# Batch stage of an audio tower: solutions in 64-column tiles, transposed by pairs, ranks one batch later, outputs copied ahead of turned rows

## The chip, the cores and the metric

One core of a Trainium2 chip. The metric is the device time of one execution in microseconds. The engines are TensorE (PE in the rows, its weight loads PEld), VectorE (DVE), ScalarE (ACT), GpSimd (POOL) and SyncE (SP, which only issues transfers here). TensorE's clock has two levels, 1.2 GHz and 2.4 GHz; the granted clock is given as a share of the higher.

## The reference

`x` is (8, 64, 750). A convolution makes `h` of (8, 750, 128); two layers of attention and experts follow, each added to `h`. The change lies in the second attention, a delta rule with 8 heads of 16, and in the hash that sends the rows to experts:

```python
def step(S, inp):
    qt, kt, vt, bt = inp
    pred = jnp.einsum('bhk,bhkv->bhv', kt, S)
    S = S + jnp.einsum('bhk,bhv->bhkv', kt, bt * (vt - pred))
    o = jnp.einsum('bhk,bhkv->bhv', qt, S)
    return (S, o)
...
yn = (y - mu) * jax.lax.rsqrt(var + EPS) * ln_g + ln_b
h = h + yn @ Wo
x = _layernorm(h)
scores = x @ W_hash.T                      # 2 of the hashes are used
buckets = jnp.mod(jnp.floor(scores * 8.0).astype(jnp.int32), 64)
pos = jnp.sum((jnp.cumsum(oh, axis=0) - 1) * oh, axis=1)   # rank of a row in its expert
valid = pos < C                            # C = 235 slots for each of 64 experts
```

## The kernel before

The program is one stage after the other. Two stages matter here.

**Solution stage** (`delta_rule`). The 750 steps of a sequence are cut into 75 chunks of C = 10, solved in order for all 8 batches at once. GpSimd copies keys and values of a chunk into `kv`, TensorE subtracts what the state predicts, VectorE solves the triangular system, TensorE adds the update to the state, ScalarE takes the state over. GpSimd copies a chunk's solutions u to `u_all` (`keep_u`, L1425), which is the place of `v_all`; VectorE waits for that copy three chunks later (`u_kept`). Every sixth chunk the state is kept in `snaps`.

**Batch stage** (`finish`). A batch's 750 steps are one tile of 30 columns and twelve of 60, in NG = 7 groups: the first tile alone, then pairs. For a group TensorE makes state products (L1728), dots of keys and queries (L1713) into four PSUM banks, VectorE masks these (L1941), TensorE weighs the solutions with them (L1740) into the outputs. The solutions must lie with steps on partitions, so u is turned: a product with the identity for each 64-column tile (`u_turned`, L1698), copied by ScalarE (`u_kept`, L1850).

The engines run the same loop over turns, seven groups a turn. Turn b works on three batches: the dots of batch b, the outputs of p = b - 1 (o turned L1755, statistics L1952, projection L1764, residual L1969, layer norm, shift L1981, rows L1885), the hash of pp = b - 2 (rows turned L1777, kept as `xT` L1871, scores L1786, `chosen` L1987, `marked`, `counted`, rank products L1794, `ranked` L2021, `placed` L2028 to L2039). Then GpSimd sends the rows by indirect transfer to their experts' slots (L1677), 12 transfers a batch, three buffers (`FRESH`). PSUM bank TURNED is shared by the turnings of u, o and x and by the projection; bank SIDE by the second half of x, the scores and the ranks. The order on each engine is the program's. ScalarE's in a turn, before:

```python
if last:
    o_kept(p)
if follows:
    masked_queries(b + 1)
...
if last:
    normalized(p)
    x_kept(p, 0)
    x_kept(p, 1)
    second_rows(p)
```

Of the kernel before, what the change touches and what calls it, by code (L numbers as in the profile page):

```python
# [20 lines left out]
B, CIN, L = 8, 64, 750  # L21
# [1313 lines left out]
TURNS = (NCH - RING) // (2 * RING)  # L1335


def delta_rule(nc, io, k_all, v_all, snaps, k_rows_dram, coef_dram, psum, ident):

    u_all = v_all  # L1340

    with Memory(nc, "delta") as m:
# [23 lines left out]
        snap_kept = m.sem("snap_kept")  # L1366
# [12 lines left out]
        def chunks(eng, body):  # L1379


            for u in range(RING):
                body(u, u, u == 0, 0, 0, 1, u % 2, None)
            with eng.Fori(0, TURNS) as i:
                for k in range(2):
                    for u in range(RING):
                        body(2 * RING * i + (RING * (k + 1) + u), u, False, 2 * i + (k + 1), 1 - k, i + (k + 1),
                             (RING * (k + 1) + u) % 2, i if k == 0 and u == 0 else None)

        with nc.Block() as block:  # L1390
            @block.sync
            def _(sp):
# [3 lines left out]
                def body(c, u, first, turn, half, uses, bank, tile):  # L1396
# [15 lines left out]
            def _(pool):  # L1412
                def body(c, u, first, turn, half, uses, bank, tile):
# [4 lines left out]
                    if not first:  # L1418
                        keep_u(c - 1, (u - 1) % RING)

                def keep_u(c, u):
# [6 lines left out]
                keep_u(NCH - 1, RING - 1)  # L1428

            @block.tensor  # L1430
            def _(pe):
# [39 lines left out]
                def body(c, u, first, turn, half, uses, bank, tile):  # L1471
# [9 lines left out]
            def _(act):  # L1481
# [25 lines left out]
                def body(c, u, first, turn, half, uses, bank, tile):  # L1507
# [16 lines left out]
            def _(dve):  # L1524
# [6 lines left out]
                def body(c, u, first, turn, k_half, uses, bank, tile):  # L1531
# [59 lines left out]
def finish(nc, io, h, stats, mean, rstd, k_all, q_all, u_all, snaps, weights, slots_dram, banks, psum, ident, ones):  # L1591

    TURNED, SIDE = 7, 4
    with Memory(nc, "finish") as m:
# [36 lines left out]
                 "xT_psum xT_ready score_psum prior_ready rank_psum rank_taken slots_ready setup_chain chain")  # L1631
# [15 lines left out]
        def filled(g, r, i):  # L1647

            lo, n = TILES[i]
            return lo, 64 if r == 0 else n  # L1650

        with nc.Block() as block:
# [32 lines left out]
            def _(pe):  # L1685
# [3 lines left out]
                def u_turned(b, part):  # L1689

                    if part == 0 and b > 1:
                        pe.wait_ge(s["z_taken"], 2 * (b - 1))
                    elif part == 1:
                        pe.wait_ge(s["um_ready"], NG * b + 4)
                    for g in range(4 * part, min(NG, 4 * part + 4)):
                        for r, i in PAIRS_OF_TILES[g]:
                            lo, n = filled(g, r, i)
                            mm = nc.tensor.matmul(psum[TURNED][r:r + n, (g % 4) * D:(g % 4 + 1) * D],  # L1698
                                                  u_all[:, b, lo:lo + n], ident[:], start=True, stop=True)
                    mm.then_inc(s["uT_psum"], 1)  # L1700

                def dots(b, g):
# [5 lines left out]
                    for r, i in PAIRS_OF_TILES[g]:  # L1708
                        lo, n = TILES[i]
                        lo, into = filled(g, r, i)  # L1710
                        for w in range(4):
                            part = slice(32 * w, 32 * w + 32)
                            mm = nc.tensor.matmul(psum[w][r:r + into, 0:2 * n].rearrange("p (a t) -> p a t", a=2),  # L1713
                                                  k_all[part, b, lo:lo + into], qm[part, b % 2, :, lo:lo + n],
# [16 lines left out]
                def weigh(b, g):  # L1731
# [3 lines left out]
                    for a in range(2):  # L1735
                        for r, i in PAIRS_OF_TILES[g]:
                            lo, n = TILES[i]
                            for w in range(4):
                                c0 = 32 * w + F * (1 - a)
                                mm = nc.tensor.matmul(o_bank(i)[32 * w:32 * w + 32, o_column(i):o_column(i) + n],  # L1740
                                                      um[r:r + STEP, b % 2, g, a, c0:c0 + 32], pm[r:r + STEP, g % 2, w, a, 0:n],
# [3 lines left out]
                def o_turned(p, part):  # L1745

                    if part == 0:
                        pe.wait_ge(s["oT_ready"], 3 * p + 3)
                        pe.wait_ge(s["um_ready"], NG * min(p + 2, B))
                        if p > 0:  # L1750
                            pe.wait_ge(s["xT_ready"], 2 * p - 1)
                    else:
                        pe.wait_ge(s["o_taken"], 2 * p + 1)
# [667 lines left out]
```

## Time and profile before

| | us |
|---|---|
| median of 3 runs (1948.89 to 1956.69) | 1949.94 |
| profiled execution, its own time | 1947.17 |
| its span | 1945.3 |
| solution stage, 1026 to 1353 | 327 |
| batch stage, 1353 to 1643.5 | 290.5 |

The profile is of one execution. A timeline row gives the start, the time to the end of the last of the merged instructions, engine, line and operation, and in brackets how long the engine stood idle before it and what released it. Times are counted from the start of the span.

### The profile page before, as it was taken

What the parts mean: (1) busy time and instruction counts of PE and PEld (TensorE: products, weight loads), DVE (VectorE), ACT (ScalarE), POOL (GpSimd) and SP (SyncE); (2) the same over time, 40 slices, a digit from 0 to 9 for tenths busy, and PEclk for the clock granted to TensorE, in tenths of its full rate; (3) what the DMA queues carried; (4) which work ended last, traced back from release to release, by engine and by line L of the source; (5) the groups of instructions that cost most, each with busy time, mean ns of one, the idle gap of its engine ahead of it and who ended that gap; (6) DMA issues with size and microseconds to landing.
All of it is one profiled execution on the core that took longest, in us unless ns stands there. A gap on an engine that the chain in (4) does not pass through costs nothing. (4 is left out here: it accounts for less than half of the span.)

```text
span 1945.3 us, 57261 instructions
## 1 busy us (share of the span) xinstructions
PE 1421.3 (73%) x17960; PEld 970.8 (50%) x17960; DVE 1006.1 (52%) x4272; ACT 934.5 (48%) x2423; POOL 422.0 (22%) x575
## 2 busy tenths in 40 slices
PE   8655399999999634765656899998777751799990
PEld 4334133433334323542325777776555540699990
DVE  1388222222222326666986899997466661233333
ACT  1144388888888421445332444444322210577870
POOL 0032100000000100004541111112035355255551
PEclk9765699999999756987765555555665655799995
DMA  3012433223331070112343333322001012967747
GB/s 75 4 48 95 101 49 49 41 32 46 47 47 24 18 283 7 32 32 92 161 192 97 86 86 86 80 75 66 3 18 32 24 31 55 282 204 209 210 137 196
DMA packets 152215, 167.83 MB, mean 86 GB/s; under 512 B 47855, under 2 KB 128957, under 8 KB 150206
## 3 DMA queue, kind: packets, MB, share of 16 engines
q1 hardware_dynamic: 132390, 133.98, 26.0%
q0 software_dynamic: 13504, 26.54, 4.2%
q10 hardware_dynamic: 6232, 6.14, 1.2%
q8 instruction: 53, 0.87, 0.2%
q14 instruction: 36, 0.29, 0.1%
HBM read 101.67 MB, written 66.53 MB: 86 GB/s over the span
## 5 line engine op out<-in xcount | busy, mean ns | idle before, releaser
L668 ACT ACTIVATE att_e<-tower_banks,att_guard 125x750 f32<-125x750 f32 x384 | 339.5, 886 | 76.3 <-PE tower_banks L565 72.1
L565 PE MATMUL tower_banks<-att_piece_b,att_piece_a 96*125 96x375 bf16 x768 | 203.4, 352 | 25.9 <-DMA att_piece_b<-head_pieces 9.7
L590 PE MATMUL tower_banks<-att_e,att_values 125*32 125x187 f32 (+2 forms) x2816 | 198.9, 356 | 14.8 <-DVEq L733 14.6
L2140 POOL DMA_INDIRECT result_rows<-experts_y,experts_index x128 | 128.1, 1001 | 133.1 <-DVE experts_y L2263 110.7
L1677 POOL DMA_INDIRECT slot_rows<-finish_rows,finish_slot_in x96 | 115.3, 1201 | 166.4 <-ACT finish_rows L1891 107.9
L565 PEld LDWEIGHTS tower_banks<-att_piece_b,att_piece_a 96*125 96x125 bf16 x768 | 82.2, 139 | 130.3 <-ACT att_e L668 99.1
L729 DVE COPY att_values<-attention_values_n 125x64 f32 (+1 forms) x96 | 18.8, 195 | 244.5 <-ACT att_e L668 227.2
L1223 POOL TENSOR_TENSOR coef_products<-delta_values_k_all 128x675 f32 (+8 forms) x72 | 76.4, 1076 | 250.4 <-PEq L1231 187.1
L1455 PE MATMUL tower_banks<-delta_kv,delta_state 32*32 32x10 f32 x4800 | 112.1, 204 | 23.3 <-ACT delta_state L1501 9.3
L2218 ACT ACTIVATE experts_inner<-tower_banks,routing_b 128x240 f32<-128x240 f32 x256 | 105.8, 462 | 46.2 <-PE tower_banks L2173 46.0
L2173 PE MATMUL tower_banks<-experts_xT,experts_w_chunks 128*128 128x240 f32 x512 | 117.8, 374 | 13.4 <-issue 12.6
L1237 PE MATMUL tower_banks<-coef_products,tower_block_sum 128*128 128x504 f32 (+5 forms) x192 | 81.8, 580 | 62.0 <-ACTq L1275 45.7
L1501 ACT ACTIVATE delta_state<-tower_banks,delta_masks 128x32 f32<-128x32 f32 x596 | 122.5, 291 | 2.2 <-PE tower_banks L1466 2.2
L1491 ACT ACTIVATE delta_coupling<-tower_banks 128x20 f32<-128x20 f32 x150 | 31.1, 207 | 192.5 <-DVE delta_prod L1552 192.5
L2181 PE MATMUL tower_banks<-routing_w,experts_inner 128*120 128x128 f32 x1024 | 122.2, 273 | 0.0
L1455 PEld LDWEIGHTS tower_banks<-delta_kv,delta_state 32*32 32x32 f32 x4800 | 97.2, 144 | 42.7 <-issue 33.6
L2181 PEld LDWEIGHTS tower_banks<-routing_w,experts_inner 128*120 128x120 f32 x1024 | 116.3, 183 | 0.0
L590 PEld LDWEIGHTS tower_banks<-att_e,att_values 125*32 125x32 f32 x2816 | 56.4, 108 | 106.9 <-issue 103.1
L1466 PE MATMUL tower_banks<-delta_u_rows,delta_k_rows 26*32 26x64 f32 x2400 | 98.6, 307 | 8.9 <-DVE delta_u_rows L1563 4.8
L819 POOL MEMSET expert_of_batch_zeros<- 128x2580 f32 x1 | 2.3, 2253 | 473.2 <-POOLq L63 473.2
L2173 PEld LDWEIGHTS tower_banks<-experts_xT,experts_w_chunks 128*128 128x128 f32 x512 | 94.4, 195 | 19.5 <-issue 13.0
L2210 ACT ACTIVATE experts_w_chunks<-routing_w 128x512 f32<-128x512 f32 x64 | 72.0, 1126 | 58.2 <-DMA routing_b<-moe_b 57.1
(259 smaller groups left out, 2710.6 us busy)
## 6 DMA issues: line engine op xcount, KB each, us to landing
routing_w<-moe_w SPq DMA_DIRECT2D x128, 256.0 KB
chunk_coefficients<-coef_out SPq DMA_DIRECT2D x8, 2812.5 KB, 8.3
delta_coef<-chunk_coefficients SPq DMA_DIRECT2D x25, 900.0 KB, 5.2
delta_k_rows<-key_rows SPq DMA_DIRECT2D x600, 5.0 KB
head_pieces<-heads_pieces SPq DMA_DIRECT2D x8, 1125.0 KB, 5.3
att_piece_a<-head_pieces SPq DMA_DIRECT2D x96, 93.8 KB
att_piece_b<-head_pieces SPq DMA_DIRECT2D x96, 93.8 KB
slot_rows<-expert_of_batch_zeros POOLq DMA_DIRECT2D x6, 1290.0 KB, 12.2
```

The source lines that it names most:

```text
L565: mm = nc.tensor.matmul(psum[2 * (q % 2) + half][0:TT, 0:HALF], piece_a[:, g, q, j * TT:(j + 1) * TT], piece_b[:, g, q, half * HALF:(half ...
L590: mm = nc.tensor.matmul(psum[4 + half][32 * q:32 * q + 32, lo:hi], values[0:TT, s % EBUFS, q, :, :].rearrange("p a f -> p (a f)"), e[0:TT, ...
L668: nc.scalar.activation(e[0:TT, s % EBUFS, q, :].rearrange("p (a t) -> p a t", a=2), psum_banks[0:TT, 2 * (q % 2):2 * (q % 2) + 2, 0:HALF], ...
L1237: nc.tensor.matmul(psum[n % RING][:, 0:(hi - lo) * width], block_sum[:], products[:, d % 3, lo * width:hi * width], start=True, stop=True) ...
L1455: mm = nc.tensor.matmul(psum[2 * x + bank][rows, C * b:C * (b + 1)], state[rows, b, :], kv[rows, u, b, 0:C], start=False, stop=True, skip_ ...
L1466: mm = nc.tensor.matmul(state_bank(x, part)[32 * w:32 * w + 32, :], k_rows[rows, u, x * BS // 2 + part, :], u_rows[rows, u, x, part, 0:64] ...
L1501: ins = nc.scalar.activation(state[:, lo:lo + BS // 2, F * head:F * head + F], state_bank(x, part).rearrange("p (b k) -> p b k", k=32)[:, ...
L1677: nc.gpsimd.indirect_dma_start(slots_dram, bass.IndirectOffsetOnAxis(slot_in[0:TT, b % FRESH, a, t:t + 1], 0), rows[0:TT, b % FRESH, a, t, ...
L2140: nc.gpsimd.indirect_dma_start(pairs_dram, bass.IndirectOffsetOnAxis(index[0:HP, u, k:k + 1], 0), y[0:HP, u, k, :], None, bounds_check=B * ...
L2173: nc.tensor.matmul(psum[j][:, 0:SLOTS], w1_chunks[:, u % 2, j, :], xT[:, u % 2, :], start=True, stop=True).then_inc(s["inner_psum"], 1)
L2181: mm = nc.tensor.matmul(psum[6 + u % 2][0:HP, k * D:(k + 1) * D], inner[:, u % 2, j, k * HP:(k + 1) * HP], w2[:, u, j, :], start=(j == 0), ...
L2218: nc.scalar.activation(inner[:, u % 2, j, :], psum[j][:, 0:SLOTS], ACT.Gelu, bias=b1[:, bass.ds(e, 1), j:j + 1].rearrange("p o j -> p (o j ...
```

## The change

The solutions get a tensor of their own, `u_all` of 64 x 13 columns a batch: a tile of 60 stands in 64 columns behind a margin of 2, the first 30 steps behind a margin of 32, and GpSimd fills the margins with zeros before the solution stage. Two tiles are 128 columns and are turned by one transposition; the keys of the dots are read from 2 columns earlier, so that rows and solutions stand on the same partitions, and the first tile's dots are made in two parts. In the batch stage the second half of x and the scores move one turn later on TensorE, ahead of the turning of o; ScalarE copies o before it keeps xT and copies the second rows; VectorE does `chosen`, `marked` and `counted` one or more groups later and `ranked` and `placed` a turn later; the second projection goes to bank SIDE.

```diff
+MARGIN = (64 - 2 * RING * C) // 2
+FIRST = MARGIN + RING * C
+PADDED = 64 * (TURNS + 1)
...
                 def keep_u(c, u, column):
-                    nc.gpsimd.tensor_copy(u_all[:, :, bass.ds(c * C, C)], u_pad[:, u, :, 0:C]).then_inc(u_kept, 1)
+                    nc.gpsimd.tensor_copy(u_all[:, :, bass.ds(column, C)], u_pad[:, u, :, 0:C]).then_inc(u_kept, 1)
+                pads.add(nc.gpsimd.memset(tiles[:, :, :, 0:MARGIN], 0.0))
+                pads.add(nc.gpsimd.memset(tiles[:, :, :, MARGIN + 2 * RING * C:64], 0.0))
+                pads.add(nc.gpsimd.memset(u_all[:, :, MARGIN:FIRST], 0.0))
+                pads.settle()
...
+        def keys(r, i):
             lo, n = TILES[i]
+            if i == 0:
+                return [(lo, 0, FIRST), (lo, FIRST, n)]
+            return [(lo - MARGIN, r, 64 if r == 0 else MARGIN + n)]
...
                 def u_turned(b, part):
-                        for r, i in PAIRS_OF_TILES[g]:
-                            lo, n = filled(g, r, i)
-                            mm = nc.tensor.matmul(psum[TURNED][r:r + n, (g % 4) * D:(g % 4 + 1) * D],
-                                                  u_all[:, b, lo:lo + n], ident[:], start=True, stop=True)
+                        lo, n = (0, 64) if g == 0 else (64 * PAIRS_OF_TILES[g][0][1], 128)
+                        mm = nc.tensor.transpose(psum[TURNED][0:n, (g % 4) * D:(g % 4 + 1) * D], u_all[:, b, lo:lo + n], ident[:])
                 def projected(p, part):
-                    if part == 1:
-                        pe.wait_ge(s["z_taken"], 2 * p + 1)
+                    if part == 1 and p > 0:
+                        pe.wait_ge(s["score_taken"], p)
                 def scores(p):
-                    pe.wait_ge(s["xT_ready"], 2 * p + 2)
+                        pe.wait_ge(s["rank_taken"], p)
                     for t in range(NT):
+                        if t == HALF_TILES:
+                            pe.wait_ge(s["xT_ready"], 2 * p + 2)
                 def ranks(p):
                     pe.wait_ge(s["prior_ready"], p + 1)
+                    pe.wait_ge(s["z_taken"], 2 * min(p + 2, B))
...
@@ TensorE's turn @@
+                        if g == 0 and older:
+                            x_turned(pp, 1)
+                            scores(pp)
                         if g == 0 and last:
                             o_turned(p, 0)
-                        if g == 0 and older:
-                            scores(pp)
-                        if g == 3 and older:
-                            ranks(pp)
+                        if g == 6 and older:
+                            ranks(pp)
                         if g == 6 and last:
                             x_turned(p, 0)
-                            x_turned(p, 1)
@@ ScalarE's turn @@
                     if last:
                         o_kept(p)
+                    if older:
+                        x_kept(pp, 0)
+                        x_kept(pp, 1)
+                        second_rows(pp)
                     if follows:
                         masked_queries(b + 1)
...
                         normalized(p)
-                        x_kept(p, 0)
-                        x_kept(p, 1)
-                        second_rows(p)
@@ VectorE's turn, now B + 3 of them @@
-                        if g == 0 and older:
+                        if g == 0 and oldest:
+                            ranked(old)
+                            placed(old)
+                        if g == 1 and last:
+                            o_statistics(p, 0)
+                        if g == 1 and older:
                             chosen(pp)
-                        if g == 1 and last:
-                            o_statistics(p, 0)
-                        if g == 1 and older:
-                            marked(pp)
...
                         if g == 2 and older:
-                            counted(pp)
+                            marked(pp)
...
+                        if g == 5 and older:
+                            counted(pp)
                         if g == 5 and last:
                             inverse_root(p, 1)
                             shifted(p)
-                        if g == 5 and older:
-                            ranked(pp)
-                        if g == 6 and older:
-                            placed(pp)
```

## Rows read from the trace of the kernel before

**Rows 1.** Windows: start and end, length, busy time by engine, clock, DMA.
```profile
1026.00:1353.00 327.00, 290.36 (x7516) 238.04 (x7517) 285.88 (x2103) 142.44 (x758) 52.15 (x224) 0.50 0.31 80
1353.00:1391.90 38.90, 29.23 (x886) 20.93 (x886) 16.90 (x62) 11.08 (x30) 3.93 (x3) 0.72 0.04 9
...
1478.50:1483.50 5.00, 4.97 (x82) 3.83 (x84) 3.59 (x17) 0.00 (x0) 0.00 (x0) 0.50 0.06 13
1483.50:1486.10 2.60, 2.51 (x84) 1.76 (x81) 1.55 (x7) 0.89 (x6) 0.00 (x0) 0.98 0.00 0
```

**Rows 2.** VectorE's timeline: start of the shift (L1981) of batches 0, 1, 2, 6, 7.
```profile
1391.90 0.17 DVE L1981 SCALAR_TENSOR_TENSOR finish_shift<-tower_mean,tower_rstd 125x6 f32<-125x6 f32 x1
...
1424.22 0.17 DVE L1981 SCALAR_TENSOR_TENSOR finish_shift<-tower_mean,tower_rstd 125x6 f32<-125x6 f32 x1
...
1454.68 0.17 DVE L1981 SCALAR_TENSOR_TENSOR finish_shift<-tower_mean,tower_rstd 125x6 f32<-125x6 f32 x1
...
1576.46 0.17 DVE L1981 SCALAR_TENSOR_TENSOR finish_shift<-tower_mean,tower_rstd 125x6 f32<-125x6 f32 x1
...
1602.40 0.17 DVE L1981 SCALAR_TENSOR_TENSOR finish_shift<-tower_mean,tower_rstd 125x6 f32<-125x6 f32 x1
```

**Rows 3.** VectorE's timeline, turn 3 and the start of turn 4.
```profile
1435.15 0.17 DVE L1987 TENSOR_SCALAR finish_score<-tower_banks 125x12 f32<-125x12 f32 x1 [6.14 <-PE tower_banks L1786]
...
1437.18 0.66 DVE L1941 TENSOR_TENSOR finish_pm<-tower_banks,finish_causal 124x480 f32<-124x480 f32 x1
...
1448.45 0.87 DVE L1969 SCALAR_TENSOR_TENSOR tower_h<-tower_banks,tower_rstd,tower_h 125x128 f32<-125x128 f32 x3 [0.98 <-PE tower_banks L1764]
...
1453.65 0.19 DVE L1962 RECIPROCAL tower_rstd<-finish_tmp 125x6 f32<-125x6 f32 x1 [1.13 <-ACT finish_tmp L1877]
...
1455.00 1.02 DVE L2021 TENSOR_TENSOR finish_product<-tower_banks,finish_hot 125x384 f32<-125x384 f32 x2
...
1458.68 0.17 DVE L2039 CAST finish_slot_in<-finish_place 125x12 int32<-125x12 f32 x1
```

**Rows 4.** TensorE's timeline in turn 4, half level but for the end.
```profile
1457.05 0.48 PE L1713 MATMUL tower_banks<-finish_qm,delta_values_k_all 32*64 32x60 f32 x8 [2.33 <-DVE finish_pm L1941]
...
1458.04 1.51 PE L1777 MATMUL tower_banks<-tower_ident,finish_rows 125*128 125x125 f32 x6
1461.67 0.62 PE L1728 MATMUL tower_banks<-delta_values_q_all,delta_values_snaps 32*32 32x60 f32 x16 [2.11 <-ACT finish_oT L1864]
...
1463.21 1.00 PE L1755 MATMUL tower_banks<-tower_ident,finish_oT 128*125 128x128 f32 x3
1464.01 2.52 PE L1786 MATMUL tower_banks<-finish_w_hash,finish_xT 128*125 128x2 f32 x12
...
1479.94 0.52 PE L1794 MATMUL tower_banks<-finish_both,finish_earlier 125*125 125x384 bf16 x1
...
1482.47 1.62 PE L1698 MATMUL tower_banks<-tower_ident,delta_values_v_all 128*64 128x128 f32 x14
```

**Rows 5.** ScalarE's timeline at the same place.
```profile
1455.26 2.41 ACT L1885 ACTIVATE finish_rows<-tower_h,finish_shift,tower_rstd 125x128 f32<-125x128 f32 x6
1458.96 1.11 ACT L1871 ACTIVATE finish_xT<-tower_banks 128x375 f32<-128x375 f32 x2 [1.30 <-PE tower_banks L1777]
...
1461.13 0.48 ACT L1864 ACTIVATE finish_oT<-tower_banks 128x360 f32<-128x360 f32 x1
```

**Rows 6.** GpSimd's timeline: first and last of the last 24 transfers.
```profile
1606.99 1.19 POOL L1677 DMA_INDIRECT slot_rows<-finish_rows,finish_slot_in  x1 [7.37 <-DVEq L2040]
...
1642.26 1.19 POOL L1677 DMA_INDIRECT slot_rows<-finish_rows,finish_slot_in  x1 [0.30 <-issue]
```

**Rows 7.** Solution stage: VectorE's start, waits 1060 to 1340; GpSimd's large fill.
```profile
1032.31 0.32 DVE L1552 TENSOR_TENSOR delta_prod<-delta_coef,tower_banks 128x50 f32<-128x50 f32 x2 [3.95 <-DMA delta_coef<-chunk_coefficients]
...
DVE delta_prod L1552 <- POOL delta_values_v_all L1425: 3.1, 6, 0.5
...
L1665 POOL MEMSET finish_um<- x1: 3464/3464/3464, 1354.6 to 1354.6; 128x4032 f32 x1
```

More of the change, by code:

```diff
@@ L11 @@
 from concourse import mybir
+from itertools import product as both_loops
 from contextlib import ExitStack
@@ L1394, in _, with body @@
                 sp.wait_ge(zeroed, 2)
-                def body(c, u, first, turn, half, uses, bank, tile):
+                def body(c, u, first, turn, half, uses, bank, tile, behind):
                     if u == 0:
@@ L1412, in _, with body @@
             def _(pool):
-                def body(c, u, first, turn, half, uses, bank, tile):
+                def body(c, u, first, turn, half, uses, bank, tile, behind):
                     if not isinstance(c, int):
@@ L1469, in add_updates, with body @@
                         mm.then_inc(s_psum[x], 1)
-                def body(c, u, first, turn, half, uses, bank, tile):
+                def body(c, u, first, turn, half, uses, bank, tile, behind):
                     residuals(c, u, 0, bank)
@@ L1505, in new_state, with body @@
                         ins.then_inc(s_ready[x], 1)
-                def body(c, u, first, turn, half, uses, bank, tile):
+                def body(c, u, first, turn, half, uses, bank, tile, behind):
                     keep_rest(c, 0, bank)
@@ L1529, in _, with body @@
                 dve.sem_inc(coef_free, 2)
-                def body(c, u, first, turn, k_half, uses, bank, tile):
+                def body(c, u, first, turn, k_half, uses, bank, tile, behind):
                     for x in range(STREAMS):
@@ L1709, in dots @@
                         lo, n = TILES[i]
-                        lo, into = filled(g, r, i)
-                        for w in range(4):
+                        for (start, into, rows_in), w in both_loops(keys(r, i), range(4)):
                             part = slice(32 * w, 32 * w + 32)
-                            mm = nc.tensor.matmul(psum[w][r:r + into, 0:2 * n].rearrange("p (a t) -> p a t", a=2),
-                                                  k_all[part, b, lo:lo + into], qm[part, b % 2, :, lo:lo + n],
+                            mm = nc.tensor.matmul(psum[w][into:into + rows_in, 0:2 * n].rearrange("p (a t) -> p a t", a=2),
+                                                  k_all[part, b, start:start + rows_in], qm[part, b % 2, :, lo:lo + n],
                                                   start=True, stop=True)
@@ L2040, in placed @@
                     dve.sem_inc(s["slots_ready"], 1)
-                for turn in range(B + 2):
-                    b, p, pp = turn, turn - 1, turn - 2
-                    now, last, older = b < B, 0 <= p < B, 0 <= pp < B
+                for turn in range(B + 3):
+                    b, p, pp, old = turn, turn - 1, turn - 2, turn - 3
+                    now, last, older, oldest = b < B, 0 <= p < B, 0 <= pp < B, 0 <= old < B
                     for g in range(NG):
```

82 lines of the change are left out of this document (45 added, 37 removed).

## The prediction

> **What bounds the kernel now.** I read the times first (median 1949.94 us; the profiled execution took 1947.17, its span is 1945.3), then the page's chain of waits. It ends in the last loads of the combining stage and says nothing of the batch stage, so I went to the windows. The batch stage runs from 1353.0 to 1643.5 us. In the solution stage ahead of it TensorE is busy for 290 of 327 us at the half level of its clock; in the batch stage's first 39 us the mean granted clock is 0.72 [rows 1]. No engine is full in the batch stage, so its length must come from waits.
>
> VectorE's timeline shows the turns. I cut them at the start S of the shift (L1981), the last thing a batch p needs before its rows are normalized: S of batches 0, 1, 2, 6 and 7 is in [rows 2]. Turn 2 lasts 32.3 us, turns 3 to 7 on average (1576.46 - 1424.22) / 5 = 30.45, turn 8 25.9.
>
> Inside turn 3 VectorE stands still in three places [rows 3]: 6.14 us ahead of `chosen` (L1987, for the hash scores), 0.98 ahead of the second residual (L1969, for the second projection) and 1.13 ahead of the second inverse root (L1962, for ScalarE's root, itself queued behind `u_kept`). From S to the start of `chosen` is stretch A: 1435.15 - 1424.22 = 10.9 us. From there to the next S is stretch B: 1454.68 - 1435.15 = 19.5 us, VectorE's own work but for the two smaller waits.
>
> What fills A is seen on ScalarE and TensorE [rows 4, 5], here one turn later: six rows normalized, six turned, `x_kept` twice, `second_rows`, the outputs copied; only then can TensorE run the state products, which waited 2.11 us for that copy, then the dots, the weighing, the turning of o and the scores (2.5 us). So a turn is a ring: shift, rows, xT, copy of o, scores, `chosen`, VectorE's work, shift.
>
> GpSimd issues a batch's 12 row transfers about 1.5 us apart, 18 us in all. At the end batch 6's begin at 1606.99, after 7.37 us of idleness, and the 24 of batches 6 and 7 run without a break to 1643.5 [rows 6]. The end of the stage therefore stands where batch 6's slots are ready.
>
> **The change, part by part.**
>
> *The head of a turn (A).* `x_kept` and `second_rows` go behind `o_kept`; the second half of x is turned in the next turn, and the scores stand ahead of the turning of o. I walk it from S = 0 at the half level, with the durations of [rows 4, 5]. ScalarE: rows from 0.25 to 2.7, copy of o to 3.5. TensorE: after the last mask of the old batch (1.05) the first dots to 1.7, weighing to 2.3, the two rank products (0.52 us and as much again, overlapping) to 3.1, first half of x turned (half of 1.51) to 3.9, state products, dots and weighing (1461.67 to 1463.21: 1.54) to 5.4, second half of x to 6.2, scores to 8.7, turning of o (1.00) to 9.7. The first half of xT is kept by 4.4 and needed at 5.4; the second by 6.9, needed at 7.4. VectorE meanwhile: first mask to 2.2, `ranked` from 3.2 to 4.4, `placed` to 6.6 (the two with a mask between them go from 1455.00 to 1458.85 in [rows 3]), second mask to 7.2. It then waits 2.5 us for the turned o. So A, which now ends at o's statistics, takes 9.7 us.
>
> *VectorE's work (B).* `ranked` and `placed` were ahead of `chosen`, in its wait, and still are ahead of B. The mask between `chosen` and the statistics (0.58 to the next start, [rows 3]) leaves B for A. The second projection goes to another bank and no longer waits for the first residual: 0.98 goes; TensorE, walked on, has it ready 0.2 us after VectorE asks. `counted` now stands between the second variance and the second root: the 1.13 go under its 1.7 us of work. B = 19.5 - 0.6 - 1.0 - 1.1 + 0.2 = 17.0. A turn is 26.7 us in place of 30.45; five turns (3 to 7) save 18.7.
>
> *Turn 2* starts its rows 1.5 us late, as TensorE's last turning of u is late in turn 1: 28.2 in place of 32.3, 4.1 saved. *Turn 8* has no masks, so the 0.6 isn't saved there; nor does it have first dots: I take 3.3. After it `ranked` and `placed` of batch 6 follow the shift as before, so the transfers move by the same sum. Batch 5's transfers begin at about 7.5 in turn 8 and end at 26; batch 6's are due at 27, so they don't hold them up.
>
> *Turning the solutions.* 26 products of 128 columns (two for each 64-column tile) become 7 transpositions. The first 14 took 1.62 us, the three transpositions of o 1.00 [rows 4]; four should take 1.1, three 0.8, with bounds of 0.5 and 1.6. In steady turns this is beside VectorE's work and worth nothing; in turns 0 and 1, where TensorE leads, it is worth 2 us.
>
> *The first dots* become two products a quarter instead of one: 16 instructions for 8. The 8 took 0.48 us; the 16 state products of the same shape, 32 x 32 by 60 columns, 0.62 [rows 4]. I take +0.14 a turn (it is in the 1.7), between 0 and 0.48, the same instructions once more. The Trainium skill, page "TensorEngine Tiling (Array Packing)", section "Instruction Overhead", speaks against this split: about 60 cycles for each matmul, so that cutting a small dimension gains nothing. At 1.2 GHz that is an estimated 50 ns each, 0.8 us for the 16, and the sum would lose 0.2 us a turn, 1.5 in all; the row with 39 ns each stands nearer.
>
> *Pads.* Three fills of 208, 208 and 240 elements in front of GpSimd's first copies in the solution stage. By the large fill (3464 ns for 4032 elements) 0.6 us in all; should a strided one cost five times that, 3. VectorE's first instruction there waits 3.95 us for a coefficient load, until 1032.31 [rows 7], and hides either; without that cover it would be a single 0.6 to 3. The copies of the solutions get another stride and address; VectorE waited for them 6 times, 3.1 us in all [rows 7]. I take 0.
>
> *The rest.* Masks and copies on two or four more partitions: the same columns, 0. Slots come 3 us later in the turn, so GpSimd's 12 transfers end 26 us after they did their turn's start; their buffers are needed a full turn later. SP's queue has nothing in this stretch. `ranks` moves from the fourth step to the seventh: its bank is free once the second residual is read (20.8), long before.
>
> *Turns 0 and 1* lie at the full level for a part now [rows 1]. In turn 4 the clock rose from 0.50 to 0.98 at 1483.5, in the turning of u [rows 1, 4]; whether seven transpositions raise it no row shows. Walked at the half level, the shift of batch 0 comes 1.9 us later than now; at today's levels 1.5 earlier. The solution stage, small products at 0.50 throughout, is the nearest row, so I take +1.9.
>
> **Sum:** -18.7 - 4.1 - 3.3 + 1.9 = -24.2 us. That is 1923 beside the profiled execution's 1947.2. This execution lies 2.8 below the median of the runs; from the median I forecast 1925.7.
>
> **Rivals.**
> 1. *The clock rises.* With TensorE's pauses of 2.1 to 2.5 us gone, a turn is denser, and the level could stay full. At the full level A ends at 7.6, where VectorE is the bound: 2 us less in six turns, and turns 0 and 1 give 3.4 back: -40, 1910. For it: in the dense end of each present turn the level rises. Against: it rises in the very products that go, and 290 busy us of 327 in the solution stage never raised it.
> 2. *A new wait takes the old one's place.* TensorE now stands at the second half of x until ScalarE has kept the first, with o's turning queued behind the scores, and the scores wait for `rank_taken`, hence for VectorE. If these hand-overs cost 2.3 us more than walked, A is 12.0, longer than now, and only a part of B's gain is left: 24.2 - 7 x 2.3 = 8, 1942. For it: six hand-overs in 9.7 us. Against: each has 0.5 us or more to spare in the walk.
> 3. *Slower: the solution copies come late.* GpSimd's copy to the padded tile, with a new address each chunk, holds VectorE's next chunk but two. From 0.34 us more on each of 72 chunks the whole gain is gone (24.2 / 72); at 0.5 the kernel takes 1962. For it: the copies already are the last to come 6 times. Against: GpSimd is busy for only 52 of that stage's 327 us [rows 1].
>
> **How the numbers follow.** 0.5% (9.7 us) is about what a measurement can tell from no change. The forecast has 0.62; its own range, with the two clocks of turns 0 and 1, the dots' bounds and the tail, is 1917 to 1934. Rival 1 has 0.20, rival 2 0.13, rival 3 0.05. The range reaches to the middle of rival 1 and leaves out most of rivals 2 and 3: 1908 to 1938. Faster than 1940: the forecast, rival 1 and half of rival 2, 0.88; the same 0.07; slower 0.05.
>
> **What would show it.** In the profile after: S to S of 26 to 27.5 us in turns 3 to 7; no wait ahead of `chosen`, one of about 2.5 us ahead of the first statistics of o, for the turned o; no wait at the second root; the second residual within 0.3 us. The copy of o ends 3.5 us after S (now 6.9). The solution stage keeps its 327 us. A granted clock above 0.65 in turns 3 to 7 speaks for rival 1, a wait at the scores or at `ranked` on TensorE for rival 2, VectorE waiting for GpSimd ahead of 1353 for rival 3. The forecast is wrong if VectorE idles more than 4 us in a turn.

## The result, and the profile after

| | before | after |
|---|---|---|
| median of the runs (range), us | 1949.4 (1944.5 to 1956.7), 4 runs | 1919.8 (1913.7 to 1922.4), 4 runs |
| ratio, 95% interval | | 0.984 (0.980 to 0.988) |
| profiled execution: own time, span | 1947.2, 1945.3 | 1922.4, 1920.6 |
| batch stage: first product of TensorE to the end of the last transfer | 285.2 | 254.6 |
| its head: first product to S of batch 0 | 33.7 | 30.8 |
| turn 2; turns 3 to 7, mean; turn 8 | 32.3; 30.45; 25.9 | 27.2; 26.44; 23.4 |

The kernel became 1.6% faster. The spans differ by 24.7 us, the batch stages by 30.6: in the profiled execution of after, the stages ahead ran 5.6 us longer (GpSimd's first instruction of the solution stage is at 1032.1, that of before at 1026.5), which no edit touches. So all that follows is read inside the batch stage. One thing about the change itself: the scores stay in their turn and only move ahead of the turning of o; what moves one turn later is the second half of x.

Windows of the kernel after: the solution stage; the head; turns 3, 5, 6 and 7, cut at S. The columns are those of [rows 1].

```profile
1032.20:1359.20 327.00, 290.95 (x7532) 238.46 (x7532) 285.71 (x2103) 141.96 (x758) 53.24 (x228) 0.50 0.31 80
...
1363.98:1394.79 30.81, 25.14 (x838) 17.30 (x838) 16.51 (x60) 9.34 (x28) 0.20 (x1) 0.78 0.03 7
...
1421.99:1448.97 26.98, 22.98 (x461) 16.61 (x461) 19.89 (x77) 7.99 (x23) 14.66 (x13) 0.50 0.13 31
...
1476.35:1503.00 26.65, 21.90 (x461) 15.97 (x461) 19.58 (x78) 8.33 (x25) 14.51 (x13) 0.56 0.14 32
1503.00:1529.65 26.65, 22.97 (x461) 16.60 (x461) 19.57 (x77) 8.18 (x25) 14.50 (x13) 0.50 0.14 32
1529.65:1554.21 24.56, 18.83 (x454) 13.46 (x454) 19.28 (x78) 5.51 (x16) 13.83 (x12) 0.57 0.13 30
```

The solution stage keeps its 327 us. TensorE is now busy for 23 us of a turn's 27, at the half level. Turn 7 is 2.1 us shorter than turn 6, with another clock. Turn 5 has nearly the same mean level as turn 7 and is no shorter than turn 6; the last section says why.

VectorE's timeline of after: S of batches 0, 1, 2, 6 and 7 (now L2000), and within turn 4 what was marked in [rows 3].

```profile
1394.79 0.17 DVE L2000 SCALAR_TENSOR_TENSOR finish_shift<-tower_mean,tower_rstd 125x6 f32<-125x6 f32 x1
1421.99 0.17 DVE L2000 SCALAR_TENSOR_TENSOR finish_shift<-tower_mean,tower_rstd 125x6 f32<-125x6 f32 x1
...
1448.97 0.17 DVE L2000 SCALAR_TENSOR_TENSOR finish_shift<-tower_mean,tower_rstd 125x6 f32<-125x6 f32 x1
...
1451.38 0.40 DVE L1960 TENSOR_TENSOR finish_pm<-tower_banks,finish_causal 62x240 f32<-62x240 f32 x1 [1.37 <-PE tower_banks L1753]
...
1458.22 0.69 DVE L1971 BATCH_NORM_STATS2 tower_stats<-tower_banks 125x6 f32<-125x128 f32 x3 [2.06 <-PE tower_banks L1769]
1459.06 0.17 DVE L2006 TENSOR_SCALAR finish_score<-tower_banks 125x12 f32<-125x12 f32 x1
...
1469.27 0.87 DVE L1988 SCALAR_TENSOR_TENSOR tower_h<-tower_banks,tower_rstd,tower_h 125x128 f32<-125x128 f32 x3 [0.28 <-PE tower_banks L1778]
...
1475.32 0.19 DVE L1981 RECIPROCAL tower_rstd<-finish_tmp 125x6 f32<-125x6 f32 x1
...
1554.21 0.17 DVE L2000 SCALAR_TENSOR_TENSOR finish_shift<-tower_mean,tower_rstd 125x6 f32<-125x6 f32 x1
1577.61 0.17 DVE L2000 SCALAR_TENSOR_TENSOR finish_shift<-tower_mean,tower_rstd 125x6 f32<-125x6 f32 x1
```

No wait stands ahead of `chosen` (L2006), 0.28 us ahead of the second residual (0.98 in [rows 3]), none ahead of the second inverse root (L1981, 1.13 before). The longest wait of a turn stands ahead of o's statistics (L1971): 2.06 us. Another, of 1.37 us, stands earlier in A, ahead of the batch's first mask (L1960). Stretch A, from S to those statistics, is 1458.22 - 1448.97 = 9.25 us, stretch B 1476.35 - 1458.22 = 18.13 here and 17.41 in turns 5 and 6.

TensorE's timeline of after, turn 0 and turn 4 ([rows 4] is the same place before).

```profile
1376.46 1.01 PE L1713 MATMUL tower_banks<-tower_ident,delta_values_u_all 128*64 128x128 f32 x4
...
1450.16 0.45 PE L1726 MATMUL tower_banks<-finish_qm,delta_values_k_all 32*32 32x60 f32 x16 [1.65 <-DVE finish_pm L1960]
1450.55 0.65 PE L1753 MATMUL tower_banks<-finish_pm,finish_um 62*32 62x60 f32 x32
...
1457.20 0.98 PE L1769 MATMUL tower_banks<-tower_ident,finish_oT 128*125 128x128 f32 x3
```

And ScalarE's at the start of turn 4, against [rows 5].

```profile
1448.55 0.61 ACT L1867 ACTIVATE finish_um<-tower_banks 128x128 f32<-128x128 f32 x3 [2.69 <-PE tower_banks L1713]
1449.23 2.42 ACT L1902 ACTIVATE finish_rows<-tower_h,finish_shift,tower_rstd 125x128 f32<-125x128 f32 x6
...
1451.98 0.45 ACT L1881 ACTIVATE finish_oT<-tower_banks 128x360 f32<-128x360 f32 x1
```

The rows start 0.26 us after S, the copy of o ends 3.46 after it, and from the first dots until o is turned TensorE has no wait shown. A is TensorE's own order there.

### The profile page after: what moved, and what is told of

Its sections match the earlier page's. It is cut to its first block and busy times, and to the rows that moved or that the text cites. A ratio compares the mean times of both kernels' runs of the same rounds, so it can differ in the third digit from the quotient of the medians.

```text
span 1920.6 us, 57168 instructions
## 1 busy us (share of the span) xinstructions
PE 1414.4 (74%) x17872; PEld 961.2 (50%) x17872; DVE 1008.5 (53%) x4272; ACT 934.4 (49%) x2423; POOL 423.1 (22%) x578
## 5 line engine op out<-in xcount | busy, mean ns | idle before, releaser
L591 PE MATMUL tower_banks<-att_e,att_values 125*32 125x187 f32 (+2 forms) x2816 | 197.3, 353 | 14.8 <-DVEq L734 14.6
L730 DVE COPY att_values<-attention_values_n 125x64 f32 (+1 forms) x96 | 18.7, 195 | 242.6 <-ACT att_e L669 221.7
```

Of the source, the lines that this page charges most:

```text
L591: mm = nc.tensor.matmul(psum[4 + half][32 * q:32 * q + 32, lo:hi], values[0:TT, s % EBUFS, q, :, :].rearrange("p a f -> p (a f)"), e[0:TT, ...
```

## The experiments

Stage and head are those of the table above; all but the medians come from one profile each. Executions of one kernel lie up to 1.4% apart, more than most edits here are worth, so the turns decide, compared at the same level of the clock.

| run | median, us | stage | head | turn 2 | turns 3 to 7, mean |
|---|---|---|---|---|---|
| u by products | 1926.2 | 262.6 | 34.9 | 27.6 | 27.14 |
| order alone, on before | 1935.3 | 270.3 | 34.1 | 29.6 | 28.25 |
| second bank undone | 1929.3 | 260.8 | 33.7 | 27.4 | 26.77 |
| counted early | 1928.0 | 262.5 | 34.1 | 26.6 | 27.47 |
| o before scores | 1925.3 | 265.9 | 31.2 | 28.4 | 28.11 |
| products and counted early | 1924.4 (one run) | 262.4 | 34.7 | 27.0 | 27.26 |
| spare transpositions | 1916.5 | 253.9 | 30.6 | 27.0 | 26.38 |
| after again | 1914.9 | 256.7 | 30.7 | 27.2 | 26.87 |
| scores in two halves | 1922.1 | 262.1 | 33.4 | 27.8 | 27.30 |
| order undone, on after | 1938.6 | 276.7 | 32.9 | 30.6 | 29.76 |

The kernel before had 1947.3 beside the first four, 1948.3 beside the next four, 1947.4 beside the last two.

**ScalarE's order, from both sides.** On the kernel before, ScalarE's order alone:

```diff
                     if last:
                         o_kept(p)
+                    if older:
+                        x_kept(pp, 0)
+                        x_kept(pp, 1)
+                        second_rows(pp)
...
                         normalized(p)
-                        x_kept(p, 0)
-                        x_kept(p, 1)
-                        second_rows(p)
```

> The kernel before with ScalarE's order alone changed: the outputs are kept in front of the x_kept copies and the second rows, which move one turn later on ScalarE with everything that hangs on them; solution tiles, turning of u and the banks stay as before. My theory: the stretch from S to the scores loses the 2.1 us that the state products waited for the kept outputs, less what the rank products now do in between; the waits ahead of the second residual (0.98) and of the second root (1.13) stay; turns of 28.4 to 29.0 us in place of 30.45, 7 turns, 10 to 14 us in all, 1936 to 1940. Rival: the gain comes from the tiles and the shorter turning of u, the order alone gives nothing: 1947 to 1951, turns of 30.4.

Turns of 28.25 us, 2.2 less than before; the ratio to before is 0.994 (0.990 to 0.998), and the stage is 14.9 us shorter, half of the whole change's 30.6. The wait ahead of the second residual stays at 0.98; that ahead of the second root stays in turns 2 and 5 (1.07, 0.80) and is 0.33 or less in the others.

On the kernel after, the order alone undone:

```diff
-                    if older:
-                        x_kept(pp, 0)
-                        x_kept(pp, 1)
-                        second_rows(pp)
...
                         normalized(p)
+                        x_kept(p, 0)
+                        x_kept(p, 1)
+                        second_rows(p)
...
-                            x_turned(pp, 1)
                             scores(pp)
...
                             x_turned(p, 0)
+                            x_turned(p, 1)
```

> The changed kernel with ScalarE's order alone undone: both halves of x are turned and kept and the second rows copied behind the normalized rows, ahead of the next batch's outputs, as before; tiles, transpositions, banks and VectorE's order stay. My theory: the order is the larger half of the gain, and the state products wait again until the outputs are kept about 7 us after S: o's statistics start 10.8 to 11.8 us after S in place of 9.25, turns of 28.5 to 29.5 us, 12 to 16 us in all, 1927 to 1935. Rival: with the scores ahead of the turning of o and the shorter turnings the order no longer matters; turns of 26.7 to 27.4, 1915 to 1922.

TensorE's timeline of this kernel, turn 4 (S at 1449.87): the state products.

```profile
1457.12 0.62 PE L1741 MATMUL tower_banks<-delta_values_q_all,delta_values_snaps 32*32 32x60 f32 x16 [2.11 <-ACT finish_oT L1881]
```

The wait of [rows 4] is back, 2.11 us again. A is 12.37 in turns 3 to 7, 3.1 us more than 9.25, and the turns 5 to 7 are 29.6, 2.95 more than the 26.65 of the changed kernel at the half level. So some 3 us a turn hang on this order: more than predicted, and nothing for the rival.

**The turning of u.** One product with the identity in place of each transposition:

```diff
-                        mm = nc.tensor.transpose(psum[TURNED][0:n, ...], u_all[:, b, lo:lo + n], ident[:])
+                        mm = nc.tensor.matmul(psum[TURNED][0:n, ...], u_all[:, b, lo:lo + n], ident[:],
+                                              start=True, stop=True)
```

> The changed kernel with one thing undone: a pair of solution tiles is turned by two instructions of TensorE (a product with the identity, 14 instructions for the two pieces of a batch) and not by one transposition (7). Tiles, copies and order stay. My theory: in the steady turns the turning of u lies beside VectorE's work, so turns 3 to 7 stay at 26.4 us on average (26.1 to 26.9); turns 0 and 1 lose up to 1 us; the kernel takes 1920 to 1922. Rival: TensorE's fewer instructions are a part of the gain: each of the 8 turns loses the 0.9 us by which the turning grows, turns of 27.3 us, 1927 in all.

The head lost 4.1 us against the first profile (at a mean level of 0.74, where that had 0.78) and the steady turns about 0.45 in A (9.67 to 9.83 in turns 3 to 6, at 9.25 before this edit); my theory missed both. ScalarE's timeline around S at 1463.12 shows the second.

```profile
1463.43 0.61 ACT L1868 ACTIVATE finish_um<-tower_banks 128x128 f32<-128x128 f32 x3 [2.25 <-PE tower_banks L1713]
1463.92 2.41 ACT L1903 ACTIVATE finish_rows<-tower_h,finish_shift,tower_rstd 125x128 f32<-125x128 f32 x6
```

The second piece of u is kept after S instead of before it, and the rows of the batch, queued behind it, start 0.80 us after S in place of 0.26. So turning u isn't beside everything: its end and S race for ScalarE.

**The second root.** `counted` back behind `marked`:

```diff
                             marked(pp)
+                            counted(pp)
...
-                        if g == 5 and older:
-                            counted(pp)
```

> The changed kernel with counted put back behind marked, so that nothing stands between the second variance and the second inverse root. The step as predicted: counted covers the root, so 0.9 to 1.1 us of wait return ahead of the second root, turns 3 to 7 of 27.4 us, 7 us in all, 1927. Rival: the root waited because ScalarE stood behind the turned solutions, and these now come earlier; without counted in front VectorE asks 1.65 us earlier, at about the time the root is ready, the wait is 0 to 0.3, turns of 26.4 to 26.7, 1920 to 1922.

The root's wait did not return in turns 3 to 7, so the step as predicted is not what happened. Yet the turn got 0.7 us longer, in A (9.88; B 17.48 in turn 6). VectorE's and ScalarE's timelines, turn 4 (S at 1451.76):

```profile
1461.64 0.69 DVE L1971 BATCH_NORM_STATS2 tower_stats<-tower_banks 125x6 f32<-125x128 f32 x3 [2.69 <-PE tower_banks L1769]
```

```profile
1452.23 0.61 ACT L1867 ACTIVATE finish_um<-tower_banks 128x128 f32<-128x128 f32 x3 [1.99 <-PE tower_banks L1713]
1452.72 2.41 ACT L1902 ACTIVATE finish_rows<-tower_h,finish_shift,tower_rstd 125x128 f32<-125x128 f32 x6
```

It is the same race: without `counted` between the last mask and S, S comes sooner after that mask, u's second piece is kept behind S, and the rows start 0.96 us after it. `counted` gives TensorE and ScalarE 1.65 us to finish with u.

With both undone (the diffs of these two runs together):

> Both edits of the first and the fourth run together: the solutions turned by 14 products, and counted behind marked. The first run had products and a late counted, the fourth transpositions and an early counted, and neither waited at the second root. Theory: either alone is enough to cover the root, so with both undone the wait is back, 0.5 to 1.0 us ahead of the second inverse root, turns of 27.5 to 28.2. Rival: the root waited in the kernel before for another reason (the order on ScalarE); no wait, turns of 27.2 to 27.6.

VectorE's timeline and TensorE's, turn 5 of this kernel:

```profile
1501.33 0.18 DVE L1982 RECIPROCAL tower_rstd<-finish_tmp 125x6 f32<-125x6 f32 x1
```

```profile
1499.01 1.30 PE L1713 MATMUL tower_banks<-tower_ident,delta_values_u_all 128*64 128x128 f32 x8
```

No wait even so, in any of turns 3 to 7. But here the eight products took 1.30 to 1.55 us, mostly at the full level, where the run with products alone had 2.15 to 2.27 at the half level. So this run does not put the old state back. The traces of the others show what the wait follows.

ScalarE takes the root only after it has kept the first piece of u, so the root hangs on the first turning of u. TensorE's and VectorE's timelines of the run with the order alone, turns 3 and 5:

```profile
1450.65 1.13 PE L1698 MATMUL tower_banks<-tower_ident,delta_values_v_all 128*64 128x128 f32 x14
...
1507.65 1.63 PE L1698 MATMUL tower_banks<-tower_ident,delta_values_v_all 128*64 128x128 f32 x14
```

```profile
1452.71 0.19 DVE L1963 RECIPROCAL tower_rstd<-finish_tmp 125x6 f32<-125x6 f32 x1 [0.29 <-ACT finish_tmp L1877]
...
1510.21 0.19 DVE L1963 RECIPROCAL tower_rstd<-finish_tmp 125x6 f32<-125x6 f32 x1 [0.80 <-ACT finish_tmp L1877]
```

A turning of 1.13 us leaves a wait of 0.29, one of 1.63 a wait of 0.80. In the nine places where before and this run wait for the turning (turns 2 to 6, and 2, 3, 5 and 6), the wait is its length less 0.83 to 0.84 us. By that, four transpositions at the half level (1.06 us) would still leave 0.2. The rest is the start. In those nine places the turning starts 0.9 us before the second variance is done; in the changed kernel and in both runs with products it starts 1.5 us or more before. The two rank products, which took 0.77 us from start to the next start in before (1448.21 to 1448.98), now stand behind it. The new bank is not the reason: with it undone, the turning starts 1.5 us before as well.

So the wait of 1.13 us went by about 0.9 of shorter turning and 0.6 of earlier start. In the changed kernel `counted` has nothing left to cover. In the run with products alone it has: there the root comes 0.6 to 0.8 us after VectorE's last mask, while `counted` still runs. No run moved the rank products alone; their share is read from the rows.

**The second bank.**

```diff
-                    if part == 1 and p > 0:
-                        pe.wait_ge(s["score_taken"], p)
+                    if part == 1:
+                        pe.wait_ge(s["z_taken"], 2 * p + 1)
...
-                        mm = nc.tensor.matmul(third(SIDE if part else TURNED, t, D)[0:TT], ...
+                        mm = nc.tensor.matmul(third(TURNED, t, D)[0:TT], ...
```

With the bank go two waits on TensorE: the turning of u waits again for both residuals of the batch whose outputs are in work, and the turning of x for the second.

> The changed kernel with the second projection put back into the bank of the first, where it waits for the first residual, as before. My theory: a wait of 0.7 to 1.0 us returns ahead of the second residual of each turn, turns 3 to 7 last 27.1 to 27.4 us in place of 26.44, the kernel gains 5 to 8 us in length, 1925 to 1928. Rival: with the outputs ready earlier the projection is no longer what VectorE waits for; the wait is 0.3 us as in the changed kernel, turns of 26.4, 1920.

VectorE's timeline, turn 6:

```profile
1515.54 0.87 DVE L1988 SCALAR_TENSOR_TENSOR tower_h<-tower_banks,tower_rstd,tower_h 125x128 f32<-125x128 f32 x3 [0.99 <-PE tower_banks L1778]
```

In turns at the half level A is 9.25 as in the changed kernel, B 18.06 in place of 17.41, the turn 27.3 in place of 26.65. The mean of its turns, 26.77, hides that, since turns 3 and 5 had the full level in a part of A (mean 0.69 and 0.63; A 7.35 and 7.85). The step holds: 0.65 us a turn.

**The clock.** Transpositions of the identity in TensorE's pauses. They write columns 360 to 488 of the bank in which the even tiles of o are summed, and disturb the sums there; only the time is read.

```diff
+                def spare(n):
+                    for _ in range(n):
+                        nc.tensor.transpose(psum[6][:, 360:488], ident[:], ident[:])
+
+                spare(14)
                 pe.wait_ge(s["wg_ready"], 1)
...
                                 from_state(b, g + 1)
+                                if g == 5:
+                                    spare(3)
                                 dots(b, g + 1)
...
                             u_turned(b + 1, 1)
+                            spare(4)
```

> The changed kernel with transpositions of the identity added to columns that nobody reads: 14 in TensorE's idle time ahead of the batch stage, 3 ahead of the last dots of a batch and 4 behind the second turning of u, where TensorE waits for VectorE's masks 1.25 and 1.65 us. They compute nothing that is used. Theory: the granted clock is what separates a head of a turn of 9.24 us (half level) from one of 7.4 (full level, turn 7), and full transpositions in the pauses lift it: the level at the head of turns 3 to 7 goes to 1.0 in most of them, turns of 24.6 to 25.2, and the first shift comes 27 to 30 us after the stage's first product in place of 30.8; 1905 to 1912. Rival: the level at the head stays 0.5, the spare transpositions are only in the way: turns of 26.9 to 27.5, 1920 to 1925.

Windows of this kernel around S at 1440.39:

```profile
1436.00:1440.40 4.40, 3.06 (x76) 1.96 (x74) 3.55 (x21) 1.46 (x8) 2.09 (x3) 0.93 0.16 40
1440.40:1442.00 1.60, 0.42 (x35) 0.36 (x43) 0.82 (x2) 1.35 (x4) 0.00 (x0) 1.00 0.00 0
1442.00:1443.00 1.00, 0.76 (x34) 0.33 (x23) 0.50 (x2) 1.00 (x4) 0.00 (x0) 1.00 0.09 16
1443.00:1449.60 6.60, 6.34 (x77) 5.26 (x81) 3.42 (x11) 4.11 (x9) 2.20 (x2) 0.53 0.05 11
```

They did lift the level, to 0.93 and 1.00 at the end of turn 3, but it fell to the half at 1443, after a pause of 2.0 us and one of 0.36, and there the long chain of A began. A stayed at 9.2 in turns 3 to 6, the head at 30.6; the kernel's 1916.5 beside 1914.9 for the changed kernel on the same chip is no gain. Only turn 7 had the full level in the long chain of its A, as in the first profile, and took 24.55. The mean of the turns, 26.38, lies below the rival's 26.9 to 27.5 as well.

**The changed kernel again.**

> The changed kernel again, on the chip of the runs beside it, so that they can be set against it: 1914 to 1922; turns of 26.4 to 27.4 us, less by 1.8 where the clock is full at their head.

1914.9 us, ratio 0.983 (0.979 to 0.987). Its turns repeat those of the first profile within 0.02 us except turn 7, which here stayed at the half level: A 9.25, 26.67 us, 2.1 more. So the stage is 256.7.

**Two tries at the wait that is left.** First o turned ahead of the scores:

```diff
                             x_turned(pp, 1)
-                            scores(pp)
                         if g == 0 and last:
                             o_turned(p, 0)
+                        if g == 0 and older:
+                            scores(pp)
...
-                            chosen(pp)
...
                             variance(p)
                         if g == 2 and older:
-                            marked(pp)
+                            chosen(pp)
...
+                        if g == 4 and older:
+                            marked(pp)
```

> The changed kernel with o turned ahead of the scores, so that VectorE gets the statistics of o about 2.5 us earlier; chosen moves behind the first variance and marked behind the second shift of masks, nothing else. My theory: a turn is a ring through VectorE, and its head is the only wait left; o's statistics start 8 us after S in place of 9.25, turns 3 to 7 last 25.0 to 25.7 us in place of 26.9 (the four of them in which the clock stayed at the half level), 7 to 10 us in all, 1910 to 1914. Rival: TensorE, 23 us busy in such a turn, or the scores, which chosen now waits for, take the place: turns of 26.6 to 27, 1918 to 1922.

VectorE's timeline, turn 4 (S at 1443.88):

```profile
1451.60 0.69 DVE L1972 BATCH_NORM_STATS2 tower_stats<-tower_banks 125x6 f32<-125x128 f32 x3 [0.54 <-PE tower_banks L1769]
1455.17 0.66 DVE L1961 TENSOR_TENSOR finish_pm<-tower_banks,finish_causal 126x480 f32<-126x480 f32 x1 [2.87 <-PE tower_banks L1726]
1456.61 0.69 DVE L1972 BATCH_NORM_STATS2 tower_stats<-tower_banks 125x6 f32<-125x128 f32 x3 [0.79 <-PE tower_banks L1769]
```

The statistics start 7.7 us after S as hoped, and the next mask then waits 2.87 us for dots that stand behind the scores: the wait moved and grew. Turns of 28.9 to 29.2 where A was at the half level, longer than either expectation.

Then the scores in two halves, where TensorE had waits:

```diff
-                            scores(pp)
...
                             o_turned(p, 1)
+                        if g == 1 and older:
+                            scores(pp, 0)
...
                             projected(p, 0)
+                        if g == 2 and older:
+                            scores(pp, 1)
```

with `chosen` behind the first residual and `marked` behind the second variance on VectorE.

> The changed kernel with the scores cut into two halves of six products, the first behind the second turning of o, the second behind the first projection, where TensorE had 0.2 and 1.3 us of waits; chosen, marked and counted follow behind the first residual, the second variance and the last masks. The run with the scores between the two turnings of o failed because the next dots, and so VectorE's masks, stood behind the whole 2.5 us of them. My theory: halves of 1.25 us fit into TensorE's waits; o's statistics start 7.7 us after S as in that run, without its wait of 2.9 us for masks; turns of 25.2 to 26.0 us at the half level, 5 to 9 us in all, 1906 to 1912 where the changed kernel has 1915. Rival: TensorE, 23 us busy in a turn, has no room at the half level wherever the scores stand; turns of 26.6 to 28, 1915 to 1925.

A is 7.73, B 19.53: the one wait became five of 0.17 to 0.77 us in B, and the turn is 27.27 us in place of 26.65. That is the rival's range; that TensorE has no room is its reason, and the five waits, all for TensorE, agree with it. No version tried beats the changed kernel.

## Why the prediction was right, and where it was not

The forecast, 1925.7, lies 5.9 us above the median after; the direction and the mechanism (a shorter ring, its remaining wait ahead of o's statistics) are what the profile shows. Its terms, against the profile:

| term | predicted, us | measured |
|---|---|---|
| turns 3 to 7 | -18.7 | -20.0 (-17.9 in the repetition) |
| turn 2 | -4.1 | -5.1 |
| turn 8, to batch 6's first transfer | -3.3 | -2.5 |
| turns 0 and 1 | +1.9 | -2.9 |
| sum | -24.2 | -30.5 |

- *The head of a turn.* A 9.7 predicted, 9.25 found; the copy of o ends 3.46 us after S (3.5), the wait ahead of o's statistics is 2.06 (2.5). This walk held in its places. The order of ScalarE that it rests on was shown from both sides: 2.2 us a turn won when it is added to before, 2.95 lost when it is taken from after.
- *VectorE's work.* B 17.0 predicted, 17.41 in turns 5 and 6, 17.73 and 18.13 in turns 3 and 4; in turn 2, which has no transfers, 16.76. What turns 3 to 6 have above turn 2 is held operations (last section), in turn 4 a stall of 0.50 us too. In turns 5 and 6, A is 0.45 us shorter and B 0.41 longer than walked, so that the turn of 26.65 meets the forecast 26.7 partly by luck.
- *The second residual* went as predicted (0.28 left, 0.65 to 0.7 back when undone).
- *The second root* went, but not for the reason given, that `counted` covers it: without `counted` there the wait stays away. It went by the shorter first turning of u (about 0.9 us) and its earlier start ahead of the rank products (0.6). `counted` pays in another way, through u's second piece and the rows.
- *Turning the solutions* "worth nothing in steady turns" was wrong: undone it costs about 0.45 us a turn, by the same race on ScalarE, and 4.1 us in the head, where I had 2. The head of 34.9 us is 0.8 to 4.3 above the heads with transpositions in the next item, so how much of the 4.1 is the turning itself stays open.
- *Turns 0 and 1: this is the mis-sized term.* It was walked at the half level because the nearest row was the solution stage, and the rise of the clock had been seen in the products that go. After, the level rose at 1377, in the four transpositions of u [1376.46 above], and stood at 1.00 from 1378 to 1394. It rose near this place, 12.5 to 14.8 us after the stage's first product, in all eight profiles that have this head with transpositions. The term came out at -2.9, near the "1.5 earlier" that the text had for today's levels. The head took 30.6 to 31.2 us in the four of them with a mean level of 0.77 to 0.82, and 32.9 to 34.1 in the four with 0.60 to 0.66, where the level fell back for a while. Even the longest is only 0.4 us over the 33.7 of before, so some 3 us of the miss lay in the clock and at most some 1.5 in the walk, as that head was not at the half level throughout either. The clock's part is read from the spread of profiles; no run set it.
- *Rival 1*, full level, came true in a part of one turn of the first profile: the level was 0.50 in the first 4.65 us of turn 7's A and 1.00 in the last 2.76. A took 7.41 (7.6 walked), with 0.22 us of wait ahead of o's statistics, and the turn 24.56.
- *The sign of being wrong*, more than 4 us of VectorE idle in a turn, does not decide. Its waits for TensorE come to 3.98 us in turns 3 to 6, just under; with the stand-stills of 0.2 to 0.5 us between its own instructions they are 4.84 to 5.36, over. In the kernel before, the two figures were 8.2 to 8.9 and 9.0 to 9.7. The sign was set too low: the walk's own waits, 1.05 to 1.8, 2.2 to 3.2, 7.2 to 9.7 and the 0.2 ahead of the residual, already add up to some 4.4.
- *The first dots* took 0.39 us from start to the next start for 16 instructions, where 8 took 0.41 before: the +0.14 was 0. The 50 ns estimated from the Trainium skill, page "TensorEngine Tiling (Array Packing)", section "Instruction Overhead", were not seen: 24 ns each.
- *Pads and solution copies* cost nothing, as predicted: three fills of 0.28, 0.28 and 0.30 us from 1032.07 to 1032.80, and the stage's 327 us stand.

GpSimd's timeline of after: the first fill, a transfer in turn 3, and the first of the last 24 ([rows 6] before).

```profile
1032.07 0.28 POOL L1431 MEMSET delta_values_u_all<- 128x208 f32 x1 [15.29 <-POOLq L64]
...
1435.66 1.19 POOL L1691 DMA_INDIRECT slot_rows<-finish_rows,finish_slot_in  x1 [0.31 <-issue]
...
1582.20 1.19 POOL L1691 DMA_INDIRECT slot_rows<-finish_rows,finish_slot_in  x1 [3.10 <-DVEq L2060]
```

Batch 6's slots still set the end: the 24 transfers follow a wait for VectorE, now 3.10 us instead of 7.37.

## What to carry to other kernels

Where a stage is a ring of engines, find the queue in which work that the next step waits for stands behind work that nobody waits for yet, and reorder that queue first: here it gave half of the gain or more without touching an operation. An edit "hidden beside other work" is hidden only if its last instruction stays ahead of the ring's next step in every queue that both use. When the clock has two levels, give each stretch a time at both, ask which chain a stretch at the full level would shorten, and let the range, not the central value, choose between them.

## What the runs showed of the hardware

VectorE's scalar operations and casts can be held by GpSimd's transfers. L218 on 125 x 6 numbers takes 0.17 us in turn 2, which has no transfers, and 0.57 to 0.62 once or twice a turn in turns 3 to 6. Example: its row at 1436.22 in turn 3 lasts 0.62, to 1436.84; the transfer instruction at 1435.66 lasts 1.19, to 1436.85.

```profile
1436.22 0.62 DVE L218 TENSOR_SCALAR finish_var<-finish_var 125x6 f32<-125x6 f32 x1
```

Of the 11 scalar operations and casts of 0.3 us or more between 1422 and 1560, each ends 1.18 to 1.20 us after such an instruction began, and each started 0.56 us or more behind that; those that start less than 0.5 us behind it aren't held. Over the twelve profiles 184 of 712 such operations that overlapped a transfer instruction took over 0.25 us, and none of 632 that did not. The Trainium skill, page "SBUF — State Buffer", section "Who interferes with whom", has the two engines share a port pair that one of them holds for a whole instruction while the other stands still; the end times agree with that, but a hold of the whole instruction does not show, as operations that start in its first 0.5 us run free. No run here took the transfers away to prove it.

The level of the clock at one place differs between executions of one kernel, and what a stretch at the full level is worth depends on where it falls. Turn 7 of the changed kernel took 24.56 us in one profile and 26.67 in the other, with nearly the same mean level, 0.57 and 0.56. In the first the level was 1.00 in the last 2.76 us of A; in the second A was at 0.50 throughout and the full level lay in B. Turn 5 of the first profile, with 0.56 and the full level in B, took 26.65 us, as turn 6 did at 0.50. In A, where VectorE waits for TensorE, the full level gave 1.8 us; in B, where VectorE's own work is the limit, it gave nothing.
